# Attention scores of two heads on the upper and lower rows of TensorE, in pairs of units

## What was changed

A unit of a self attention becomes one head by all 256 queries, and one of a cross attention two heads by all queries. Units are taken in pairs: S, T and E of units n and n+1 stand in the list together, at even n. The two units of a pair belong to heads on the lower and the upper 64 rows; each matmul of the scores contracts 64 rows, the two halves are issued in turn, and each writes its own bank. For heads of 64 the keys lie on their own rows without zeros; for heads of 16 a half holds the keys of one head with zeros for the other three. `kbd` shrinks to half and is no longer cleared. `W_ada` is loaded by two transfers into `kbd` and `qT`. The output transposes yield one block of 128 features for all queries, and the output projection walks blocks first.

```diff
+    def block(self, j, hh):
+        x = j // 2 * self.hu + hh
+        m, w = x // self.NM, x % self.NM
+        return m, w, self.NM * (j % 2) + w
+    def product_blocks(self, j):
+        if self.split:
+            return [(j - j % 2 + e, j % 2) for e in (0, 1)]
+        return [(j, hh) for hh in range(self.hu)]
...
-        return [(what, n - lag) for what, lag in (("S", 0), ("T", 2), ("E", 0), ("AV", 4)) if 0 <= n - lag < self.U]
+        out = [(what, n - lag + e) for what, lag in (("S", 0), ("T", 2), ("E", 0)) for e in (0, 1)
+               if n % 2 == 0 and 0 <= n - lag < self.U]
+        return out + [("AV", n - 4)] * (0 <= n - 4 < self.U)
...
-        kbd = [sb(f"kbd{k}", [P, H, N]) for k in (0, 1)]
+        kbd = [sb(f"kbd{k}", [P, 8, N]) for k in (0, 1)]
...
-                g.memset(kbd[par][:, :, :], 0.0)
...
-                        for hh in (0, 1):
-                            r = slice(64 * hh, 64 * hh + 64)
-                            dst = kv[r, 2 * m + hh:2 * m + 4:2, :]
-                            last = g.tensor_tensor(dst, view(t1[j % 2])[r], view(sh[j % 2])[r], ALU.add)
-                        last.then_inc(st.qk_out, 1)
+                        g.tensor_tensor(kv[:, 0, m:m + 2, :], view(t1[j % 2]), view(sh[j % 2]), ALU.add)\
+                            .then_inc(st.qk_out, 1)
...
-                            kv[:, 8 * m:8 * m + 8, :],
-                            ksb[:, m, 0:st.NK].unsqueeze(1).to_broadcast([P, 8, st.NK]),
-                            headmask[:, :].unsqueeze(2).to_broadcast([P, 8, st.NK]), ALU.mult)
+                            kv[:, :, m, :],
+                            ksb[:, m, 0:st.NK].unsqueeze(1).to_broadcast([P, 4, st.NK]),
+                            halfmask[:, :].unsqueeze(2).to_broadcast([P, 4, st.NK]), ALU.mult)
...
-                        elif what == "S":
+                        elif what == "S" and j % 2 == 0:
...
-                            if j >= 2:
-                                pe.wait_ge(st.p_ready, B * st.U + j - 1)
-                            elif follows:
-                                pe.wait_ge(own.st.p_ready, (own.B + 1) * own.st.U + j - 1)
-                            grp, rest = j // (TT * st.UI), j % (TT * st.UI)
-                            tt, h0 = rest // st.UI, grp * st.HG + (rest % st.UI) * st.HU
                             kv = kview(t)
-                            step = min(st.HU, st.TH)
-                            for h in range(h0, h0 + st.HU, step):
-                                c = (h - h0) * st.NK
-                                last = te.matmul(ps_s[j % 2][:, c:c + step * st.NK],
-                                                 qT[t.par][:, h // st.TH, tt * P:(tt + 1) * P],
-                                                 kv[:, h:h + step, :], start=True, stop=True)
-                            last.then_inc(st.s_ready, 1)
+                            for blk in range(st.HU):
+                                hh, tt = blk // TT, blk % TT
+                                for e in (0, 1):
+                                    if blk == 0 and j >= 2:
+                                        pe.wait_ge(st.p_ready, B * st.U + j - 1 + e)
+                                    elif blk == 0 and follows:
+                                        pe.wait_ge(own.st.p_ready, (own.B + 1) * own.st.U - 1 + e)
+                                    m, w, _h = st.block(j + e, hh)
+                                    r = slice(64 * e, 64 * e + 64)
+                                    last = te.matmul(ps_s[e][:, blk * st.NK:(blk + 1) * st.NK],
+                                                     qT[t.par][r, m, tt * P:(tt + 1) * P], kv[r, w, m, :],
+                                                     start=True, stop=True)
+                                    if blk == st.HU - 1:
+                                        last.then_inc(st.s_ready, 1)
...
-                            pe.wait_ge(st.pt_copied, B * st.U + j + 1)
+                            pe.wait_ge(st.pt_copied, B * st.U + (j - j % 2 + 2 if st.split else j + 1))
...
-                            for tt in range(TT):
+                            for kt in range(kt_n):
                                 if st.att:
-                                    pe.wait_ge(st.oT_done, B * st.NO + st.NO - TT + tt + 1)
-                                for kt in range(kt_n):
-                                    if not st.att and tt == 0 and kt % 2 == 0:
-                                        pe.wait_ge(st.g_ready, B * 4 + kt // 2 + 1)
+                                    pe.wait_ge(st.oT_done, B * st.NO + kt + 1)
+                                elif kt % 2 == 0:
+                                    pe.wait_ge(st.g_ready, B * 4 + kt // 2 + 1)
+                                for tt in range(TT):
```

More of the change, by code:

```diff
@@ L76, in __init__ @@
             self.U = self.NG * TT * self.UI
+            self.NM = 64 // DH
+            self.hu = self.HU // TT
+            self.split = self.hu > self.NM
             self.NO = self.NG * TT
@@ L117, in __init__, with turned_free @@
             self.g_ready = sem("g_ready")
+    def block(self, j, hh):
[6 more added lines that the diff above has]
+        return [(j, hh) for hh in range(self.hu)]
+    def turned_free(self, j):
+        return j - j % 2 + 2 if self.split else j + 1
     def stats(self, whose):
@@ L278, in build @@
         headmask = sb("headmask", [P, 8])
+        halfmask = sb("halfmask", [P, 4])
         halfpow = sb("halfpow", [P, 2])
@@ L354, in build @@
         pj_free = [sem(f"pj_free{k}") for k in (0, 1)]
-        mod_w = {name: kbd[name == "W_ada"][:, :, :].rearrange("p h n -> p (h n)") for name, *_ in weights["mod"]}
+        mod_w = kbd[0][:, :, :].rearrange("p h n -> p (h n)")
+        ada_w = [t[1][:, :, :].rearrange("p h n -> p (h n)")[:, 0:6 * D] for t in (kbd, qT)]
         def wview(st, name):
@@ L366, in kview @@
         def kview(t):
+            st = t.st
             flat = kbd[t.par][:, :, :].rearrange("p h n -> p (h n)")
-            return flat[:, 0:H * t.st.NK].rearrange("p (h n) -> p h n", h=H)
+            return flat[:, 0:st.NM * st.M * st.NK].rearrange("p (w m n) -> p w m n", w=st.NM, m=st.M)
         class Batch:
@@ L434, in _ @@
             for name, k, n, at, src in weights["mod"]:
-                sp.dma_start(mod_w[name][:, at:at + k * n].rearrange("p (k n) -> p k n", k=k),
-                             src.rearrange("(k p) n -> p k n", p=P)).then_inc(mod_w_in[name == "W_ada"], 16)
+                if name == "W_ada":
+                    for kt in range(k):
+                        sp.dma_start(ada_w[kt], src[kt * P:(kt + 1) * P, :]).then_inc(mod_w_in[1], 16)
+                else:
+                    sp.dma_start(mod_w[:, at:at + k * n].rearrange("p (k n) -> p k n", k=k),
+                                 src.rearrange("(k p) n -> p k n", p=P)).then_inc(mod_w_in[0], 16)
             def load_x(t, b):
@@ L502, in _ @@
             pool.wait_ge(ident_step, 6)
+            g.tensor_tensor(halfmask[:, :], headmask[:, 0:4], headmask[:, 4:8], ALU.add).then_inc(ident_step, 1)
+            pool.wait_ge(ident_step, 7)
             def blank(st, par):
                 t = Batch(st, 0, par)
-                g.memset(kbd[par][:, :, :], 0.0)
                 for kt in range(st.KT):
@@ L731, in run @@
                             if j >= 4:
-                                act.wait_ge(st.av_done, B * st.U + j - 3)
+                                act.wait_ge(st.av_done, B * st.U + st.turned_free(j - 4))
                             elif follows:
-                                act.wait_ge(own.st.av_done, (own.B + 1) * own.st.U + j - 3)
+                                act.wait_ge(own.st.av_done,
+                                            own.B * own.st.U + own.st.turned_free(own.st.U + j - 4))
                             a.activation(probT[j % 4][0:st.KP, HI, :], ps_t[j % 2][0:st.KP, :], ACT.Copy,
@@ L738, in run @@
                             act.wait_ge(pj_ready, count)
[L739 to L742, removed]
+                            a.activation(oT[:, HI, j, :], ps[:, 0:N], ACT.Copy).then_inc(st.oT_hi, 1)
                         elif what == "F1":
@@ L811, in _ @@
             dve.wait_ge(param_in, 64)
-            dve.wait_ge(ident_step, 6)
+            dve.wait_ge(ident_step, 7)
             def norm(t):
@@ L884, in run @@
                             dve.wait_ge(st.oT_hi, B * st.NO + j + 1)
[L885 to L888, removed]
+                            dst = oT[:, :, j, :]
+                            v.tensor_tensor(dst[:, LO], ps[:, 0:N], dst[:, HI], ALU.subtract).then_inc(st.oT_done, 1)
                             dve.wait_ge(st.oT_done, B * st.NO + j + 1)
@@ L991, in _ @@
                     last.then_inc(mod_mm, 1)
-                    pe.wait_ge(mod_w_in[1], 16)
-                w = mod_w[name][:, at:at + k_ * n_].rearrange("p (k n) -> p k n", k=k_)
+                    pe.wait_ge(mod_w_in[1], 16 * KD)
```

(63 more changed lines are left out.)

## The computation

```python
# block 0 (adaptive layer norm ahead of each part)
q, k, v = heads(h @ wq), heads(ctx @ wk), heads(ctx @ wv)   # self: ctx = h; cross: ctx = ln(context)
q, k = rope(q), rope(k)
a = softmax(einsum('bhnd,bhmd->bhnm', q, k) * DH ** -0.5)
x = einsum('bhnm,bhmd->bhnd', a, v).reshape(b, n, H * DH) @ wo + bo + x
x = gelu(ffn_in @ ff_w1 + ff_b1) @ ff_w2 + ff_b2 + x
# block 1: the same with heads of 16, no rope, 6-way modulation of a bare layer norm
```

## Baseline

| | |
|---|---|
| time, median of 3 runs | 1709.64 us (1709.09 to 1711.18) |
| span of the profiled execution | 1706.0 us |
| busy share: PE, PEld, DVE, ACT, POOL | 83%, 61%, 65%, 52%, 34% |
| scores on PE (L1098) | 427.1 us, x896 records, two for each float32 matmul |
| row maximum on DVE (L947) | 258.7 us, x384, mean 674 ns |
| exponentials on ACT (L726) | 357.7 us, x1024 |
| transposes of probabilities on PE (L1110) | 236.4 us, x1536 |
| low half of the split on DVE (L953) | 262.7 us, x384, mean 684 ns |
| keys written on POOL (L571, L578) | 125.8 us x128, 86.4 us x32 |

### Profiler output for the unedited kernel

How to read it: one execution, slowest core, us unless ns; L and a number is a source line. 1 busy time by engine, 2 the same in 40 slices (tenths; PEclk the granted TensorE clock), 3 DMA queues, 4 the chain that set the end, 5 groups by cost and what they waited for, 6 DMA issues and landing times.

```text
span 1706.0 us, 36598 instructions
## 1 busy us (share of the span) xinstructions
PE 1417.3 (83%) x12608; PEld 1044.0 (61%) x12608; DVE 1101.5 (65%) x2376; ACT 888.3 (52%) x2175; POOL 584.8 (34%) x559
## 2 busy tenths in 40 slices
PE   4599899899688887887877897888898987787788
PEld 4366667666456665665656775666665665555677
DVE  3587687678668666657756444676667765656553
ACT  1155454454445443434434554666666666666564
POOL 2663365246235543434432114322222331212121
PEclk9899999999989988988978998999999999998899
DMA  6300000000200100000010211000000011001110
GB/s 183 33 26 14 15 1 14 15 14 1 65 14 16 40 16 16 15 9 6 15 38 13 63 37 38 25 14 19 18 12 21 16 41 30 15 29 38 38 38 31
DMA packets 51713, 46.93 MB, mean 28 GB/s; under 512 B 15297, under 2 KB 49153, under 8 KB 51585
## 3 DMA queue, kind: packets, MB, share of 16 engines
q1 hardware_dynamic: 42272, 30.93, 6.3%
q10 hardware_dynamic: 9312, 14.36, 3.1%
HBM read 32.61 MB, written 12.66 MB: 27 GB/s over the span
## 4 chain that ended last, share of the span: by engine, by line
PE 30%; DVE 29%; issue 20%; ACT 14%; POOL 3%; DMA 2%; ACTq 1%; DVEq 1%; SPq 0%; POOLq 0%
PE ps_j L1163 12%; PE ps_j L1012 6%; PE ps_s L1098 6%; DVE negmax L947 5%; ACT prob L726 4%; DVE sh L914 4%; DVE probT L953 4%; DVE t L912 3%; PE ps_t L1110 3%; ACT t L749 2%; DVE oT L887 2%; ACT probT L735 1%; PE ps_o L1134 1%; DVE stats L819 1%; DVE xhat L833 1%
## 5 line engine op out<-in xcount | busy, mean ns | idle before, releaser
L726 ACT ACTIVATE prob<-ps_s,negmax 128x256 f32<-128x256 f32 (+1 forms) x1024 | 357.7, 419 | 271.5 <-DVE negmax L947 270.8
L1098 PE MATMUL ps_s<-kbd,qT 128*128 128x512 f32 (+2 forms) x896 | 427.1, 571 | 28.8 <-ACT prob L726 14.6
L735 ACT ACTIVATE probT<-ps_t 128x512 f16<-128x512 f32 (+1 forms) x384 | 229.9, 599 | 311.9 <-PE ps_t L1110 305.8
L1012 PE MATMUL ps_j<-hT,wsplit 128*128 128x256 f16 x2208 | 279.5, 283 | 70.3 <-DVE hT L873 33.2
L947 DVE TENSOR_REDUCE negmax<-ps_s 128x2 f32<-128x512 f32 (+1 forms) x384 | 258.7, 674 | 88.8 <-PE ps_s L1098 61.1
L1110 PEld LDWEIGHTS ps_t<-ident,prob 128*128 128x128 f32 (+1 forms) x1536 | 195.7, 143 | 178.3 <-issue 163.7
L953 DVE SCALAR_TENSOR_TENSOR probT<-ps_t,probT 128x512 f16<-128x512 f32 (+1 forms) x384 | 262.7, 684 | 42.5 <-ACT probT L735 40.9
L1012 PEld LDWEIGHTS ps_j<-hT,wsplit 128*128 128x128 f16 x2208 | 218.6, 101 | 114.2 <-DVEq L917 40.4
L1163 PE MATMUL ps_j<-wsplit,oT 128*128 128x256 f16 x1728 | 231.6, 298 | 29.4 <-ACTq L753 13.9
L1110 PE MATMUL ps_t<-ident,prob 128*128 128x128 f32 (+1 forms) x1536 | 236.4, 278 | 3.2 <-ACT prob L726 3.2
L538 POOL TENSOR_TENSOR xb<-xt,rowsb 128x512 f32<-128x512 f32 x48 | 65.5, 1364 | 482.4 <-DVE xhat L833 293.1
(11 more groups left out here) (98 smaller groups left out, 1454.3 us busy)
## 6 DMA issues: line engine op xcount, KB each, us to landing
x_after_sa<-yt SPq DMA_DIRECT2D x16, 256.0 KB, 2.2
xt<-x_after_sa SPq DMA_DIRECT2D x16, 256.0 KB, 2.7
x_after_ca<-yt SPq DMA_DIRECT2D x16, 256.0 KB, 2.2
xt<-x_after_ca SPq DMA_DIRECT2D x16, 256.0 KB, 2.7
wload<-in_L_xcond_sa_wkv ACTq DMA_DIRECT2D x4, 512.0 KB, 7.4
xt<-in_x SPq DMA_DIRECT2D x8, 256.0 KB, 2.7
x_after_ff<-yt SPq DMA_DIRECT2D x8, 256.0 KB, 2.2
xt<-x_after_ff SPq DMA_DIRECT2D x8, 256.0 KB, 2.6
```

Source lines behind the costliest of these rows:

```text
L726: last = a.activation(prob[j % 2][:, c], ps_s[j % 2][:, c], ACT.Exp, bias=negmax[j % 2][:, hh:hh + 1])
L735: a.activation(probT[j % 4][0:st.KP, HI, :], ps_t[j % 2][0:st.KP, :], ACT.Copy, scale=P_SCALE).then_inc(st.pt_hi, 1)
L1012: last = te.matmul(ps_out, lhsT(a_, k, r), rhs(b_, k, r), start=(n == 0), stop=(n == len(todo) - 1))
L1098: last = te.matmul(ps_s[j % 2][:, c:c + step * st.NK], qT[t.par][:, h // st.TH, tt * P:(tt + 1) * P], kv[:, h:h + step, :], start=True, st ...
```

## On the chip

Run time went up by 3.5%.

The changed kernel takes 1767.99 us, median of 4 runs (1766.15 to 1777.71), against 1709.37 us before (1708.71 to 1711.18): a ratio of 1.0348, with a 95% interval of 1.0318 to 1.0378. It is slower by 3.5%.

A forecast was written before the change was run, and what follows sets the result against it. The prediction took the kernel to be bound by TensorE's order where the change acts. Its terms, -17, +28, -14, +15 and -6 us, summed to +6 us, giving 1716 us, in a range from 1650 to 1775.

The forecast's parts named there:

- five terms: Whole kernel, estimated over eight batches each: -17, +28, -14, +15 and -6 us, in all +6 us.
- the mechanism named for block 1's self attention: A pair fills both score banks and probability buffers; its scores precede transposes, these the exponentials, so ScalarE waits each round.
- The forecast of the round: Self attention: ScalarE waits about 0.05 + 0.95 + 0.60 us, then works 2.88 us; about 4.5 us, 2.25 per unit.
- this premise: Scores: if the two halves of the rows run at once, a pair takes 0.95 us in place of 1.90.
- a time beyond 1760 us: Whole kernel: if the halves do not overlap, each round grows by another 0.95 us and the time passes 1760.
- Block 0's self attention: Projections in most rounds keep much of the 0.95 us per pair: about 2 us a batch, -17 us.
- that VectorE takes it: Block 0 self attention: the saving of 0.95 us per pair is kept until VectorE limits it, about 2 us a batch.
- Block 1's self attention: Eight rounds of 4.5 us and 3 to 4 us of rest, 40 us against 36.4: +28 us over eight batches.
- block 0's cross attention: Block 0 cross attention: faster by 14 us over eight batches, given without a working.
- Block 1's cross attention: 14 units in 50 us, eight exponentials a round and little between: +15 us over eight batches.
- Keys, clearing and output projection: Shorter GpSimd work on the keys, no clearing and an earlier output projection: -6 us.
- The way to a faster time: All four attentions: projections fill the rounds, 0.95 us kept on 192 pairs, 182 us, some 70 reaching the end: 1640 us.

## Review

### Why the prediction was right on the direction and short on the size

The prediction said slower, 1716 us in a range of 1650 to 1775; the time is 1767.99 against 1709.37 before. It had +6 us as a sum; measured are +58.6. The range holds the time by 7 us, and the sum was five terms of either sign that nearly cancelled, so the direction was not safe by it (slower stood at 0.53, faster at 0.39); the mechanism named for block 1's self attention was right.

**The main cause is the pairing of the units, and it was named.** Scores of both units of a pair fill both score banks and stand ahead of the transposes, these ahead of the copies, these ahead of the exponentials, and the next pair's scores need both score banks back. With the pairing alone put into the kernel before, on full rows and with TensorE's instructions unchanged, the kernel took 1781.86 us, 4.2% more. In block 1's self attention a round of a pair then takes 4.32 us and in the changed kernel 4.35, where two units one at a time took 3.38. With one move on TensorE, the first unit's transposes ahead of the next scores, the round fell to 3.86 us and the whole to 1741.39 us. The forecast of the round, about 4.5 us, was right, by two small errors that offset each other: 1.80 us in place of 1.60 from the last exponential to the first copy, then 2.55 us in place of 2.88 for copies and exponentials. By stage the pairing alone cost 6.8 and 15.2 us in block 0's self and cross attention, 24.7 and 25.4 us in block 1's, more than the whole change.

**The halves do run side by side, and the rounds leave little of it.** The prediction took 0.95 us for the scores of a pair on the two halves in place of 1.90. Where both banks are free the trace has 1.07 us, from 1185.71 to 1186.78, for the eight records of a pair up to the first transposes, which is 1.78 times the pace of before and as long as one unit alone on a half takes (1.06 us). So this premise held, and a time beyond 1760 us, which the prediction named as the sign of halves that do not overlap, came with halves that do. In a round of block 1's self attention it hardly counts: the halves' matmuls are issued in turn, so all but the first wait for the second unit's bank, and the transposes start 1.11 us after the last exponential; with the pairing alone on full rows the first unit's scores already run beside ScalarE's work, and the same stretch is 1.15 us. On four row tiles of 32 rows with 512 columns the Trainium skill ("TensorE: Matmul & The Clock Gate", Part 3, Measured speedup vs the span model) states 3.07 times; no run here has four tiles. The Trainium skill also says ("TensorEngine Tiling (Array Packing)", Key Properties) that a change of tiling mode drains the engine; this agrees with the trace, where the weights of the first transposes load at 1108.60, with their first matmul, after 0.33 us of idle time of the loads, while before they were loaded at 1215.97, 0.43 us ahead of it.

**Block 0's self attention**, forecast at -17 us, gave -11.4. Its inner batches went only from 55.8 to 55.2 us; 7.5 us of it come from the handover to cross attention (79.4 to 71.9 us). That most of the 0.95 us per pair would not reach the end was right; that VectorE takes it was not tested. The pairing alone had this handover at 74.5 us, and everything but the pairing had it at 79.7, so most of this gain goes with the pairing.

**Block 1's self attention**, forecast at +28 us, cost +44.4. The inner batches, 37.7 to 40.8 us, are what the rounds were expected to cost: 3 us each, 24 for eight, and the pairing alone cost the stage 24.7. The rest is a batch of 51.9 us where code is fetched at one turn's start, about 10 us (TensorE idle for 4.36 us without a wait, then 24 us of the batch at the lower clock), and 4 to 5 us more in each of the first and the last batch, which no run took apart.

**The step that failed is block 0's cross attention**: forecast -14 us, measured +11.6. The prediction gave the -14 without a working; it is about half of what 32 pairs would save at 0.95 us each. Nothing was kept: a turn's second batch stayed at 47.6 us, and the first batch of the loop's second and third turn, of four, grew from about 51 to 58 and 55 us. Two costs stand in the way. The pairing is one: alone, on full rows and with no code fetched in the turns between the first and the last, it took the stage from 375.6 to 390.8 us, of which the halves give a part back. TensorE's code is the other: the change takes a turn of this stage from about 1,455 to 1,580 TensorE records, and code is then fetched in these two turns, where before none was. With 160 small instructions a turn added to the kernel before, the same fetches came and the stage took 385.3 us in place of 375.6, in one run; with 128 instructions a turn taken out of the changed kernel they went, and it took 379.1 in place of 387.2. So 8 to 10 us of the 25.6 by which the term was off go with the fetches, and the rest is the saving that did not come, against which the pairing's 15.2 us stand. The prediction counted instructions nowhere, and set the pairing's round against the saving in block 1 alone.

**Block 1's cross attention**, forecast at +15 us, cost +16.1; the pairing alone on full rows cost it 25.4, so the near hit is one of the net and not shown for its parts. Keys, clearing and output projection, forecast at -6, show no gain of their own in the feed-forward stages or elsewhere that a run isolates.

**The clock makes it worse, and was left out.** In rounds TensorE waits for ScalarE, and in the changed kernel its granted clock is at the lower level for 109 us of block 1's self attention in place of 20, and for 107 us in place of 38 of its cross attention. Rounds alone do not bring this: with the pairing alone on full rows, where scores take TensorE longer, it was 27 us in the self attention. That the clock matters is shown by the changed kernel with a third of the value products left out of two stages: less work, no code fetched in the stage's second and third turn, and block 1's self attention went up from 371.9 to 383.3 us, with 161 us at the lower level; a round at that level took 5.47 us in place of 4.35.

**The parts do not add.** The half rows without the pairing took 1775.31 us: a unit's scores cost 1.06 us in place of 0.95 there, and the second and third turn of block 1's self attention fetched code (a batch of 48 to 49 us in place of 40). So either half of the change alone costs at least as much as both: together they lose 58.6 us, the overlap of the halves giving some back. Of the 44.4 us of block 1's self attention about 24 are the rounds; how the other 20 divide between fetched code and the lower clock cannot be told from these runs, since they come in the same batches. The way to a faster time, 1640 us by projections that fill the rounds, did not come: in block 1's self attention 26 of the 44 pairs at the full clock whose records are all there took the 1.79 us of a pair that waits for its second bank, so its projections fill too few rounds.

### What to carry to other kernels

Before putting two units of a pipeline with two buffers into one step, add up the chain from the last use of the buffers to the next: if the pair takes all buffers, the engines work in turn, and a faster matmul shortens the round only by what stands on that chain. Matmuls of two units that are issued in turn wait, all but the first, for the later of the two banks. Count the instructions of a loop turn on each engine before and after, since a turn that no longer stays loaded pays at each start. When an engine off the critical path is given less to do, look at its clock: it may come to stand on the path at half speed.

### What the runs showed of the hardware that was not expected

- TensorE's code for a turn of 1,455 to 1,475 records was fetched in none of the loop's inner turns (the second and third of four); at 1,580 and more in block 0's cross attention it was fetched in each inner turn, at about 4 to 7 us a turn; at about 1,600 in block 1's self attention it was fetched in each inner turn (two runs, 8 to 9 us a turn), in one of the two (the changed kernel and the one with exponentials ahead of copies), or in none (the kernel before with small matmuls added).
- The scores of two units side by side on the half rows took 1.06 to 1.07 us for what took 1.90 on full rows; one unit alone on a half also took 1.06, against 0.95.
- Taking TensorE instructions out raised a stage from 371.9 to 383.3 us, with 161 us in place of 109 at the lower granted clock.
